# Attention of the third graph layer: score, leaky maximum and weighted sum regrouped over three engines

**Profiler page.** One profiled execution on the slowest core, in us unless ns is written; L12 is line 12 of the kernel. 1 busy time (PEld: TensorE's weight loads), 2 busy tenths in 40 slices (PEclk: granted clock), 3 DMA queues, 4 the chain that ended last, 5 costly groups with the idle time before them and its releaser, 6 DMA issues.

```text
span 1813.2 us, 18055 instructions
## 1 busy us (share of the span) xinstructions
PE 1465.1 (81%) x5877; PEld 915.8 (51%) x5878; DVE 875.4 (48%) x1796; ACT 569.0 (31%) x1208; POOL 406.8 (22%) x330
## 2 busy tenths in 40 slices
PE   6788882649899997489999984787595979987699
PEld 3344441637667664245555552454374644874244
DVE  2376675652212112357776625774785222662332
ACT  1154451501111111367777622441130210431010
POOL 1377771000000000635543000332000001730000
PEclk9899996759999998789999987899655989998899
DMA  8777786004675342745445001222001245620122
GB/s 293 286 239 235 235 267 259 30 29 140 209 243 181 133 139 93 165 97 105 100 98 128 0 24 52 70 72 84 0 1 35 94 150 181 191 81 23 47 70 87
DMA packets 117800, 225.03 MB, mean 124 GB/s; under 512 B 13392, under 2 KB 56016, under 8 KB 116960
## 3 DMA queue, kind: packets, MB, share of 16 engines
q1 hardware_dynamic: 78192, 117.03, 19.0%
q0 software_dynamic: 29952, 88.30, 17.8%
q10 hardware_dynamic: 9584, 18.79, 3.1%
HBM read 205.79 MB, written 18.28 MB: 124 GB/s over the span
## 4 chain that ended last, share of the span: by engine, by line
PE 58%; DVE 15%; issue 11%; POOL 6%; DMA 5%; ACT 4%; DVEq 0%; POOLq 0%; SPq 0%; ACTq 0%
PE bank L1653 21%; PE bank L1905 8%; PE bank L2163 5%; PE bank L2121 5%; PE bank L1918 4%; POOL edge_rows L594 3%; PE bank L1705 2%; DMA pair_logits<-logit,pair 2%; PE bank L1939 2%; PE bank L1861 1%; DVE work L1343 1%; PE bank L1636 1%; PE bank L1753 1%; DMA pair_logits_odd<-logit,pair 1%; POOL big L641 1%
## 5 line engine op out<-in xcount | busy, mean ns | idle before, releaser
L582 POOL TENSOR_TENSOR rstd<-varp,half 128x3 f32<-128x3 f32 x12 | 12.5, 1044 | 886.3 <-DVE varp L997 585.3
L1653 PE MATMUL bank<-wring,hold 128*128 128x512 f32 x384 | 177.8, 609 | 7.0 <-DVE hold L1318 7.0
L1653 PE MATMUL bank<-wring,xT 128*128 128x512 f32 x288 | 131.7, 617 | 3.1 <-ACT xT L678 3.1
L1653 PEld LDWEIGHTS bank<-wring,hold 128*128 128x128 f32 x384 | 73.9, 195 | 89.4 <-issue 74.8
L1636 PE MATMUL bank<-ident,xn 128*128 128x128 f32 x96 | 22.5, 425 | 99.9 <-DVE xn L1000 99.9
L1263 DVE SCALAR_TENSOR_TENSOR big<-bank,b1e,big 128x128 f32<-128x128 f32 (+1 forms) x64 | 24.6, 384 | 154.4 <-ACT big L769 154.4
L720 ACT ACTIVATE leak<-bank 128x512 f32<-128x512 f32 x96 | 52.1, 594 | 143.7 <-PE bank L1806 143.7
L1653 PEld LDWEIGHTS bank<-wring,xT 128*128 128x128 f32 x288 | 56.9, 199 | 75.4 <-issue 70.8
L1815 PE MATMUL bank<-leak,wsel 128*8 128x256 f32 x384 | 92.0, 395 | 0.4 <-DVE logit L1060 0.4
L1806 PE MATMUL bank<-ident,edge_rows 128*128 128x128 f32 x384 | 55.9, 292 | 39.5 <-DVE edge_rows L1044 39.5
L2163 PE MATMUL bank<-wring,xT 128*128 128x512 f32 x192 | 87.5, 602 | 0.0
(11 more groups left out here) (327 smaller groups left out, 3258.3 us busy)
## 6 DMA issues: line engine op xcount, KB each, us to landing
wring<-in_L_ffn_W SPq DMA_DIRECT2D x64, 512.0 KB, 4.8
more<-in_L_ffn_W SPq DMA_DIRECT2D x48, 512.0 KB, 5.6
wring<-in_L_ffn_experts SPq DMA_DIRECT2D x16, 512.0 KB, 4.4
wring<-in_L_gnn_W SPq DMA_DIRECT2D x12, 512.0 KB, 5.2
pair_logits<-leak ACTq DMA_DIRECT2D x3, 1536.0 KB, 15.9
pair_logits_odd<-leak ACTq DMA_DIRECT2D x3, 1536.0 KB, 20.6
big<-pair_logits SPq DMA_DIRECT2D x3, 1536.0 KB, 13.6
edge_rows<-pair_logits_odd SPq DMA_DIRECT2D x3, 1536.0 KB, 16.8
```

What stands on the lines that cost most here:

```text
L1653: last = pe.matmul(out, lhs(k), rhs(k), start=(k == 0), stop=(k == n - 1))
```

**Starting point.**

- time, median of 3 runs: 1807.99 us (1807.77 to 1810.88)
- profiled execution: 1814.88 us, span 1813.2 us
- busy share of the whole span: TensorE 81%, weight loads 51%, VectorE 48%, ScalarE 31%, GpSimd 22%
- third layer's attention, from the first score to the first output op: 1293.28 to 1368.46 us
- its turning of blocks (L1854), 72 matmuls: 17.3 us, 423 ns each
- its score ops on VectorE: L1476, L1477, L1478, L1479, 24 of each: 618, 558, 553, 153 ns
- its copies of turned blocks on ScalarE (L902), 24: 491 ns each
- last weighing done, then last turning from 1358.63, then two weighted sums from 1360.58: 7.78 us for the two
- output: three pairs of VectorE ops of 692 ns: from 1368.46 us

**Reference program.**

```python
N_HEADS, D_PRIME = 8, 64
v_src, v_tgt = edge_index
for h in range(8):
    Wx = x @ Ws[h] + Wb[h]                       # 384 x 64
    s = Wx[v_tgt] @ a_w[h, :64] + Wx[v_src] @ a_w[h, 64:] + a_b[h]
    s = leaky_relu(s, negative_slope=0.2)        # one score for each edge
    alpha = segment_softmax(s, v_tgt)            # over the edges of one target
    outs.append(segment_sum(alpha[:, None] * Wx[v_src], v_tgt))
out = stack(outs, axis=1).reshape(384, 512)
x = x + out                                      # layer norm ahead of it
```

**Modification.** The target part of the score is no longer added on VectorE. `score` adds only source row and mask; ScalarE takes four times the positive part of score plus target part (`above`); one VectorE operation adds the two and keeps the row maximum; `shifts` turns the maxima of the three tiles into the bias of the exponential, which also has the scale 0.2 (the target part itself cancels in the softmax). Both buffers are doubled over the heads, VectorE works through a head in four blocks of three tiles with the weighing of the previous head between, and the waits of an instruction for its predecessor are gone. The weighted sums have the values (128 columns, two heads) stationary and 384 columns of weights moving; the half of the result that belongs to the head is copied to SBUF by ScalarE (even heads) or VectorE (odd heads), and at the end 12 blocks are turned back. `source_row` now stands ahead of `turn_head` on TensorE.

```diff
--- before.py
+++ after.py
@@ -230,7 +230,10 @@
         brel = bigf[:, 7168:9216].rearrange("p (a n) -> p a n", a=4)
         hidT = bigf[:, 0:3072].rearrange("p (f n) -> p f n", f=8)
         negm = bigf[:, 0:1152].rearrange("p (t n) -> p t n", t=NT)
-        srow = bigf[:, 1152:2304].rearrange("p (a n) -> p a n", a=3)
+        srow, above = (bigf[:, lo:lo + 2304].rearrange("p (u t n) -> p u t n", u=2, t=NT) for lo in (3584, 5888))
+        shift = cmp8[:, 1, 0:12, 0].rearrange("p (h t) -> p h t", t=NT)
+        target4 = cmp8[:, 1, 12:24, :].rearrange("p a b -> p (a b)")[:, 0:NT * HEADS].rearrange("p (t h) -> p t h", t=NT)
+        headsT = hold[:, 2, :].rearrange("p (c n) -> p c n", c=KT)
 
         y3 = bigf[:, 0:EARLY * NT * DIM].rearrange("p (n d) -> p n d", d=DIM)
         qT2 = bigf[0:8, 2304:2688]
@@ -255,7 +258,7 @@
         table_g, tab_sum = sem("table_or_attr_product"), sem("table_sum")
         at_loaded, at_hi, at_lo = map(sem, ("attr_loaded", "attr_high", "attr_low"))
         em_ready = sem("edge_onehot_ready")
-        z_sum, z_r, z_turned, leaky_r, logit_r = map(sem, ("edge_rows_added", "leaky_rows_ready", "edge_rows_turned", "turned_rows_copied", "logit_ready"))
+        z_sum, z_r, z_turned, leaky_r, logit_r = map(sem, ("edge_rows_added", "leaky_rows_ready", "edge_rows_turned", "turned_rows_or_odd_heads_copied", "logit_ready"))
         rows0_written = [sem("source_rows_written"), sem("destination_rows_written")]
         count_g, far_r = sem("count_product"), sem("source_distance")
         pairs_r, filled, written = map(sem, ("pair_rows_ready", "table0_filled", "table0_written"))
@@ -300,9 +303,9 @@
 
         routed0, routed2 = Routed(0, 2 * SE), Routed(2, SE)
         row_used = sem("rows_used")
-        quant_c, sums_r = sem("quantized_signs"), sem("group_sums")
+        quant_c, sums_r = sem("quantized_signs"), sem("group_sums_or_leaky_scores")
         sel_ready = sem("selector_ready")
-        dots_g, dots_r, logit_g, em_a, wa_r = map(sem, ("head_dots", "head_dots_ready", "logit_turned", "source_onehot_ready", "wa_placed"))
+        dots_g, dots_r, logit_g, em_a, wa_r = map(sem, ("head_dots", "head_dots_or_even_heads_copied", "logit_turned", "source_onehot_or_positive_part", "wa_placed"))
         expert3_g, y3_out, folded = sem("expert3_product"), sem("expert3_out"), sem("expert3_folded")
 
         def wslot(s, k):
@@ -901,14 +904,28 @@
                     act.wait_ge(e_turned, (HEADS + h) * NT + d + 1)
                     act.activation(eT[:, h % 2, d, :], bank[d][:, 0:NODES], ACT.Copy).then_inc(eT_ready, 1)
 
+            def even_head(h):
+
+                if h % 2 == 0:
+                    act.wait_ge(y_g, HEADS + h + 1)
+                    act.activation(headsT[0:HD, h // 2, :], bank[6][0:HD, 0:NODES], ACT.Copy).then_inc(dots_r, 1)
+
             for h in range(HEADS):
                 for t in range(NT):
-                    n = h * NT + t
-                    act.wait_ge(score_r, n + 1)
-                    step(act.activation(srow[:, t, :], srow[:, t, :], ACT.Exp, bias=mneg[:, t, h:h + 1]), exp2_r)
+                    act.wait_ge(score_r, h * NT + t + 1)
+                    if h >= 2:
+                        act.wait_ge(sums_r, 12 * JT1 + (h - 2) * NT + t + 1)
+                    act.activation(above[:, h % 2, t, :], srow[:, h % 2, t, :], ACT.Relu, scale=4.0, bias=target4[:, t, h:h + 1]).then_inc(em_a, 1)
                 if h:
                     turned_weights(h - 1)
+                if h >= 2:
+                    even_head(h - 2)
+                act.wait_ge(max_r, NT + h + 1)
+                for t in range(NT):
+                    score = srow[:, h % 2, t, :]
+                    act.activation(score, score, ACT.Exp, scale=0.2, bias=shift[:, h % 4, t:t + 1]).then_inc(exp2_r, 1)
             turned_weights(HEADS - 1)
+            even_head(HEADS - 2)
             load_rows(3, 3)
 
             turn(xT)
@@ -1467,36 +1484,65 @@
             step(dve.tensor_copy(stats[:, 0:1], stats[:, 1:2]), row_used)
             for t in range(NT):
                 step(dve.tensor_scalar(negm[:, t, :], count[:, t, :], 0.0, -1e30, ALU.is_equal, ALU.mult))
+            step(dve.tensor_scalar(target4, pq[:, 0, :, :], 4.0, None, ALU.mult))
             dve.wait_ge(pqT_g, 1)
             step(dve.tensor_copy(qT2, bank[3][0:8, 0:NODES]), pqT_r)
 
             def score(h, t):
 
                 dve.wait_ge(srow_g, h + 1)
-                step(dve.scalar_tensor_tensor(srow[:, t, :], bank[3 + h % 2][:, 0:NODES], pq[:, 0, t, h:h + 1], negm[:, t, :], ALU.add, ALU.add))
-                step(dve.scalar_tensor_tensor(srow[:, t, :], srow[:, t, :], 0.2, srow[:, t, :], ALU.mult, ALU.max))
-                step(dve.tensor_reduce(small1[:, 0, 0:1], srow[:, t, :], AX.X, ALU.max))
-                step(dve.tensor_scalar(mneg[:, t, h:h + 1], small1[:, 0, 0:1], -1.0, None, ALU.mult), score_r)
+                if h >= 2:
+                    dve.wait_ge(weighed, (h - 2) * NT + t + 1)
+                dve.tensor_tensor(srow[:, h % 2, t, :], bank[3 + h % 2][:, 0:NODES], negm[:, t, :], ALU.add).then_inc(score_r, 1)
+
+            def leaky_score(h, t):
+
+                dve.wait_ge(em_a, ET + h * NT + t + 1)
+                score = srow[:, h % 2, t, :]
+                dve.tensor_tensor_reduce(score, score, above[:, h % 2, t, :], 1.0, NONE, ALU.add, ALU.max, mneg[:, t, h:h + 1]).then_inc(sums_r, 1)
+
+            def shifts(h):
+
+                dve.wait_ge(sums_r, 12 * JT1 + (h + 1) * NT)
+                if h >= 4:
+                    dve.wait_ge(exp2_r, (h - 3) * NT)
+                dve.tensor_scalar(shift[:, h % 4, :], mneg[:, :, h], -1e28, -0.2, ALU.max, ALU.mult).then_inc(max_r, 1)
 
             def weigh(h, t):
 
                 dve.wait_ge(exp2_r, h * NT + t + 1)
                 if h >= 2:
                     dve.wait_ge(e_turned, NT * (HEADS + h - 1))
-                step(dve.tensor_tensor_reduce(eh[:, h % 2, t, :], srow[:, t, :], count[:, t, :], 1.0, 0.0,
-                                              ALU.mult, ALU.add, den[:, t, h:h + 1]), weighed)
+                dve.tensor_tensor_reduce(eh[:, h % 2, t, :], srow[:, h % 2, t, :], count[:, t, :], 1.0, 0.0,
+                                         ALU.mult, ALU.add, den[:, t, h:h + 1]).then_inc(weighed, 1)
+
+            def odd_head(h):
+
+                if h % 2:
+                    dve.wait_ge(y_g, HEADS + h + 1)
+                    dve.tensor_copy(headsT[HD:P, h // 2, :], bank[7][HD:P, 0:NODES]).then_inc(leaky_r, 1)
 
             for h in range(HEADS):
                 for t in range(NT):
                     score(h, t)
-                    if t:
-                        weigh(h, t - 1)
-                weigh(h, NT - 1)
+                if h:
+                    for t in range(NT):
+                        weigh(h - 1, t)
+                for t in range(NT):
+                    leaky_score(h, t)
+                shifts(h)
+                if h >= 3:
+                    odd_head(h - 3)
+            for t in range(NT):
+                weigh(HEADS - 1, t)
+            odd_head(HEADS - 3)
+            dve.wait_ge(weighed, HEADS * NT)
             step(dve.tensor_scalar(den[:, :, :], den[:, :, :], 1e-30, None, ALU.max))
             step(dve.reciprocal(den[:, :, :], den[:, :, :]))
-            dve.wait_ge(y_g, 2 * HEADS)
+            odd_head(HEADS - 1)
             for t in range(NT):
-                step(dve.tensor_tensor(heads(y[:, t, :]), heads(bank[5 + t][:, :]), per_head(den, t), ALU.mult))
+                dve.wait_ge(y_g, 2 * HEADS + t + 1)
+                step(dve.tensor_tensor(heads(y[:, t, :]), heads(bank[3 + t][:, :]), per_head(den, t), ALU.mult))
                 step(dve.tensor_tensor(x[:, t, :], x[:, t, :], y[:, t, :], ALU.add))
 
 
@@ -2076,16 +2122,39 @@
                     pe.wait_ge(sel_ready, 1)
                 pe.matmul(bank[3 + h % 2][:, 0:NODES], sel8[:, h, :], qT2, start=True, stop=True).then_inc(srow_g, 1)
 
-            turn_head, weighted = attend(HEADS, weighed, 0)
+            turn_head, _ = attend(HEADS, weighed, 0)
+
+            def weighted2(h):
+                pe.wait_ge(eT_ready, (HEADS + h + 1) * NT)
+                if h >= 2:
+                    pe.wait_ge(leaky_r if h % 2 else dots_r, (2 * ET if h % 2 else PAIRS) + h // 2)
+                for d in range(NT):
+                    last = pe.matmul(bank[6 + h % 2][:, 0:NODES], vn[:, d, h // 2 * P:(h // 2 + 1) * P], eT[:, h % 2, d, :],
+                                     start=(d == 0), stop=(d == NT - 1))
+                last.then_inc(y_g, 1)
+
+            def turn_back(c):
+                pe.wait_ge(dots_r, PAIRS + c + 1)
+                pe.wait_ge(leaky_r, 2 * ET + c + 1)
+                for t in range(NT):
+                    last = pe.transpose(bank[3 + t][:, c * P:(c + 1) * P], headsT[:, c, t * P:(t + 1) * P], ident[:, :])
+                    if c == KT - 1:
+                        last.then_inc(y_g, 1)
+
```

(11 more changed lines are left out.)

**Outcome.** The kernel now needs 1.3% less time.

The changed kernel took 1792.5 us (median of 5 runs, 1777.0 to 1794.1) beside 1808.6 us for the kernel before; the ratio is 0.9873, interval 0.9848 to 0.9898, or about 23 us less. The profiled execution took 1776.97 us, at the low end, so the two spans (1813.2 and 1775.3 us) must not be subtracted: 16 us of that difference lie ahead of the third layer, in code that the change does not touch. What can be compared is the distance between the layer normalisation ahead of the attention and the one behind it, which the small GpSimd operation marks. In the kernel before it went from 1266.59 to 1375.97 us, 109.4 us.

The account below looks back on a forecast made before the run. VectorE and TensorE were taken to share the bound; with the clock risen, VectorE and ScalarE pace a head at 6.1 us. Heads give 14 us, final sums about 2, turning back costs 2: 14 us gained, 1794 us, range 1787 to 1805.

Parts of the forecast that it names:

- two engines held the stage: Third layer's attention, before the change: a head takes 8.09 us, VectorE busy 27.4 of 30 us, TensorE needing 7.8 us.
- the clock would rise, and the streaming sums would raise it: Changed stage: new sums stream nearly 4 us in one piece, so TensorE's clock reaches 2.4 GHz for most of it.
- The forecast's comparison: Support for the clock's rise: the first layer's attention, with TensorE busy without a gap, stands at 1.00.
- the gain hangs on the clock: Changed stage: with the clock at half, TensorE paces a head at 7.6 us and only about 3 us are gained.
- TensorE's steady pace: Heads at half clock: turning, weighted sum and source row on TensorE pace each head at 7.6 us.
- nothing much: Start of the changed stage: it would come earlier by nothing much, so no gain was counted.
- VectorE's passes: Each head: nine remaining passes at 558 ns plus about 40 of handoff, 5.4 us; with shift and half a copy 5.9.
- 14 had been forecast: Heads of the stage: VectorE and ScalarE pace one at 6.1 us, gaining 7 x 2.0 = 14 us.
- ScalarE's exponentials wait for the copies of the turned blocks: ScalarE in each head: exponentials wait for the previous head's copies, a ring of about 6 us.
- The final sums: Weighted sums at the end of the stage: a gain of about 2 us.
- the turning back: End of the stage: turning the result blocks back costs 2 us.
- The way to a slower time: ScalarE reloads its table between positive part and exponential, 16 times 1.28 us, ending near 1820 us; slower had chance 0.04.

**Why the prediction was right in its direction and too small in its size.**

**The main cause.** The third layer's attention was held by VectorE's chain of operations for each head, 8.1 us long, with each operation waiting for its own predecessor (VectorE was busy for 51.9 of the 57.2 us of the heads), and the change shortened that chain to about 5 (4.6 us in a head in which VectorE never waited for another engine). TensorE, at 7.4 to 7.8 us a head, stood close behind, and the last part of the gain came only with the new weighted sums. The combinations show it, by the distance between the layer normalisations around the stage:

| scores | weighted sums | distance, us |
|---|---|---|
| old | old | 109.4 |
| old | new, weights streaming | 110.1 |
| new, with the waits kept | new | 92.9 |
| new | old | 92.9 |
| new | new | 86.5 and 84.2 |

With the new sums in both, regrouping the scores gives 17 us, dropping the waits 6 to 9 more. The new sums give nothing under the old scores and 6 to 9 us under the new ones. The whole times agree in the first point: 1.0023 of the kernel before with the new sums alone, 0.9862 with the new scores alone. They don't order the kernels with the new scores: 0.9862 with the old sums, 0.9909 with the waits kept, 0.9873 and 0.9899 with everything.

**Right: two engines held the stage.** The forecast had VectorE at 8.1 us a head and TensorE at 7.8, and that is why neither half alone gives the whole. With only TensorE's part changed, TensorE waited 3.9 to 4.9 us ahead of every second turning and the heads took 58.4 us instead of 57.2; with only the scores changed, TensorE ran without a gap at 7.4 us a head.

**Right: the clock would rise, and the streaming sums would raise it.** The granted clock was 0.50 through the heads with the old sums, under old and new scores alike, and 0.68 with the new sums alone, 0.84 and 0.90 with the whole change, that is 1.2 GHz giving way to 2.4 GHz from the third or fourth head on. The forecast's comparison does not carry this, though: it pointed at the first layer's attention, where TensorE is busy without a gap and stands at 1.00, but with the new scores over the old sums TensorE was busy for 44.8 of 45.9 us and stood at 0.50. So of its two reasons only the one on the new sums is borne out.

**Wrong: "the gain hangs on the clock".** The forecast held that with the clock at half only about 3 us would be gained. With the old sums, and 0.50 granted in every head, the distance fell by 16.5 us, some 3 of them from a clock that rose in the last sums. The forecast took TensorE's steady pace, 7.6 us, for all heads. The middle heads did take 7.4. But the first head, which has no weighted sum yet, fell from 8.75 to 4.9 us, and the last two, which have no source row to make, from 8.1 to 5.7 each. The forecast had no term for them. The filling of the pipeline, from the first score to the first turning, gave 2.2 us more (8.2 to 6.0), where the forecast had "nothing much".

**Wrong in size, and the largest miss: VectorE's passes.** They were costed at 558 ns and 40 of handoff, which is the price with a wait behind each, although the diff takes those waits out. That gave 6.1 us for a head. With the waits put back a pair of heads late in the stage took 5.8 and 6.2 us, close to that; without them it was 4.6 and 5.8. In the changed kernel the passes start 470 to 510 ns apart, while each still shows about 556 ns, since one starts before the one ahead has ended. ScalarE's three exponentials take 1.61 us instead of 1.90. So the seven distances from turning to turning, 5.5 and 5.3 us on average, gave 18.9 us in the first trace and 20.2 in the second, where 14 had been forecast. With the waits back they gave 13.5, close to the 14, and that is in part luck: a head of 7.9 us at the low clock and the short first and last, of 5.8 and 5.0, offset each other. The Trainium skill, "VectorE: DVE Perf Modes", section "The DRAIN you can't avoid", has it from a chain of eight tensor copies that a semaphore after each operation costs nothing extra. For the operations here the measurement differs and decides: three additions took 1.74 us with the waits and 1.49 without. The same section of the Trainium skill says that a next operation that is not held starts earlier than the end of the flush behind its predecessor; with that the traces agree, as weighings of 0.55 us started 0.48 us apart.

**Missed: a wait through a copy.** The forecast had ScalarE's exponentials wait for the copies of the turned blocks. It did not have the wait that came: ScalarE's copy of an even head's result stood ahead of the next exponentials and waited for TensorE's sum, so every second head took 5.8 us and not 4.6, and 7.7 at the low clock. With the copy behind the exponentials the heads fell from 37.0 and 38.3 to 34.4 us, the long ones to 5.2; the 0.7 us by which they still differ from the short ones goes with VectorE's own copy of an odd head. The Trainium skill, "TensorE: Matmul & The Clock Gate", section "Architectural detail: the array is 16× 32×32, not 1× 128×128", has ScalarE and VectorE take their queues strictly in order; the 1.34 us that ScalarE idled ahead of that copy, with the exponentials behind it, agrees.

**Wrong in size: the end.** The final sums were to give 2 us and the turning back to take 2, nothing in all. From the last head's turning to the first output operation it was 9.8 us before and 6.9 after, 2.9 less: with the clock at 1.00 a weighted sum takes 2.1 us instead of some 3.9, so the two at the end give about 3.6, and of the turning back, 1.8 us in all, half is hidden ahead of the last sum.

**The way to a slower time did not come.** The forecast feared that ScalarE would load its table again between positive part and exponential, 16 times 1.28 us. The stage shows a single load of 1.28 us, as before.

**What stays open.** The stages ahead of this one ended anywhere from 1250.6 to 1270.4 us in the traces of kernels that are alike there. Why is not settled, and it is as large as the gain in question. The stage behind took 100.4 to 100.9 us in four of the traces, at a clock of 0.84, and 104.3 to 104.4 in three, at 0.81. So the 6 to 9 us of the new sums and of the waits are shown within the stage and not in the whole time, where the intervals overlap. Over this stage and the next, they are 5 to 6 us (193.4 and 193.3 us against 187.4 and 188.5). From the normalisation ahead of the stage to the end of the program it is 546.6 us before and 524.7 and 522.6 after, 529.5 with the old sums and 526.1 with the waits kept. All these are of single executions. Which part of the regrouping of the scores gives the 17 us (work moved to ScalarE, fewer passes, doubled buffers, blocks of three tiles) was not tried, nor what the source row ahead of the turning does.

**What to carry to other kernels.**

Where two engines each hold a stage within a few per cent, shortening one gives only the rest between them in the steady part, but the whole difference in the heads at either end where the other engine has less to do: sum the ends one by one. When a diff removes waits of an engine for itself, cost its operations by their start-to-start distance without a wait, not by duration plus handoff. In an engine's queue, put a copy that waits for a slow engine behind the work that the next step needs.

**What the runs showed of the hardware.**

VectorE's additions, leaky maxima and weighings of 128x384 float32 elements show 0.55 to 0.56 us each with and without waits, but in the changed kernel they started 0.47 to 0.51 us behind the previous one (the additions: 1.49 us for three, less one of 0.55, over two), and 0.59 to 0.65 us with the waits put back. ScalarE's three exponentials took 1.61 us without and 1.90 with. The granted clock of TensorE stayed at 0.50 through 45 us in which its busy time was 98% (44.8 of 45.9 us, turnings and sums of 64 columns), and rose within the first three heads in both executions of the changed kernel, with sums of 384 columns instead, though TensorE was busy for less of the time (29.1 of 38.3 us and 27.3 of 37.0). The first layer's attention, with turnings and sums like the old ones but no source rows between them, had stood at 1.00; what makes the difference between these two was not tried.
